# A graph network on one core: the self product of the last layer moves from the dense stage into two edge stages

**Profile.** How to read it: one execution, slowest core, us unless ns; L and a number is a source line. 1 busy time by engine, 2 the same in 40 slices (tenths; PEclk the granted TensorE clock), 3 DMA queues, 4 the chain that set the end, 5 groups by cost and what they waited for, 6 DMA issues and landing times. The chain is left out here.

```text
span 4377.3 us, 71616 instructions
## 1 busy us (share of the span) xinstructions
PE 3601.5 (82%) x19261; PEld 2511.9 (57%) x19261; DVE 3148.9 (72%) x8009; ACT 2397.0 (55%) x5541; POOL 2900.9 (66%) x2636
## 2 busy tenths in 40 slices
PE   2999999999985888699987998775646567789997
PEld 2788788888863555455554554553325455445554
DVE  4899999999965999699992332554655445689996
ACT  2788888888855888466662222443333334334443
POOL 2777777777746888566646442776767777665555
PEclk9999999999997999899998998777887668899998
DMA  2677775555532343455546663664545444444443
GB/s 58 174 195 190 188 199 199 192 198 190 197 145 89 110 115 99 138 179 182 180 151 208 185 185 115 205 196 151 149 127 181 142 140 141 160 74 83 80 85 40
DMA packets 362382, 658.57 MB, mean 150 GB/s; under 512 B 75406, under 2 KB 139587, under 8 KB 362236
## 3 DMA queue, kind: packets, MB, share of 16 engines
q1 hardware_dynamic: 220876, 453.63, 32.6%
q0 software_dynamic: 91968, 113.47, 13.8%
q10 hardware_dynamic: 49392, 89.94, 5.6%
HBM read 300.04 MB, written 359.48 MB: 151 GB/s over the span
## 5 line engine op out<-in xcount | busy, mean ns | idle before, releaser
L1393 POOL DMA_INDIRECT sage_rows<-table,kept_src_rows x392 | 383.0, 977 | 285.1 <-issue 111.0
L1393 POOL DMA_INDIRECT gcn_rows<-table,kept_src_rows x392 | 390.7, 997 | 138.8 <-issue 118.8
L2064 POOL DMA_INDIRECT out_x<-relational_total,relational_add_row x196 | 315.3, 1609 | 219.9 <-DMA out_x<-relational_total,relational_add_row 156.1
L712 PE MATMUL dense_bank<-dense_w_lr,dense_g_f 128*128 128x128 f32 (+1 forms) x3136 | 368.8, 276 | 9.4 <-ACT dense_g_f L783 7.6
L712 PEld LDWEIGHTS dense_bank<-dense_w_lr,dense_g_f 128*128 128x128 f32 (+1 forms) x3136 | 359.9, 193 | 10.9 <-ACT dense_g_f L783 8.6
L2140 ACT ACTIVATE relational_weighed<-relational_low,relational_coef 128x128 f32<-128x128 f32 x784 | 218.9, 376 | 198.6 <-PE relational_low L2105 198.6
L319 ACT ACTIVATE dense_h<-dense_xr,dense_norm_shift,dense_norm_scale 128x128 f32<-128x128 f32 (+1 forms) x784 | 311.3, 481 | 1.1 <-DVE dense_norm_shift L296 1.1
L1422 DVE TENSOR_TENSOR_SCAN sage_sums<-run_mask,sage_sums,sage_bank 128x512 f32<-128x512 f32 (+1 forms) x98 | 125.4, 1280 | 227.2 <-PE sage_bank L336 223.6
L336 PE MATMUL gcn_bank<-gcn_ident,gcn_rows 128*128 128x128 f32 x392 | 80.2, 341 | 230.9 <-DVE gcn_rows L1410 230.8
L909 POOL DMA_INDIRECT row_of_node<-kept_slot_rows,kept_put_rows x196 | 195.1, 996 | 107.8 <-DVE dense_rate_b L842 57.9
L1143 POOL DMA_INDIRECT attend_src<-table,kept_src_ids x196 | 212.3, 1083 | 48.7 <-issue 47.2
(11 more groups left out here) (294 smaller groups left out, 10387.3 us busy)
## 6 DMA issues: line engine op xcount, KB each, us to landing
table<-dense_h SPq DMA_DIRECT2D x144, 512.0 KB
table<-dense_tab SPq DMA_DIRECT2D x144, 512.0 KB
attend_x_row<-slots_x_rows SPq DMA_DIRECT2D x98, 256.0 KB, 2.9
table<-attend_row SPq DMA_DIRECT2D x98, 256.0 KB
sage_x_f<-slots_x_f SPq DMA_DIRECT2D x98, 256.0 KB, 3.5
table<-sage_row ACTq DMA_DIRECT2D x98, 256.0 KB
slots_x_f<-sage_next_x ACTq DMA_DIRECT2D x98, 256.0 KB
gcn_own<-table SPq DMA_DIRECT2D x98, 256.0 KB, 3.0
```

The costliest lines, as they stand in the source:

```text
L712: ins = pe.matmul(bank[u][:wd, j, :], g[:, j, :wd], w_lr[:, c, side * D:(side + 1) * D], start=(c == 0), stop=(c == 1))
L1393: pl.indirect_dma_start(self.rows[u][:, t, :], None, self.table, bass.IndirectOffsetOnAxis(ap=self.idx[:, self.ph.down(i, u), t:t + 1], ax ...
L2064: pl.indirect_dma_start(out, bass.IndirectOffsetOnAxis(ap=add_row[u][:, t:t + 1], axis=0), total[u][:, t, :], None, compute_op=ALU.add).th ...
```

**Starting point.**

| what | value |
|---|---|
| time, median of 3 runs | 4391.72 us (4389.66 to 4394.9) |
| profiled execution | 4379.48 us, span 4377.3 us |
| TensorE busy | 3601.5 us (82%) |
| VectorE busy | 3148.9 us (72%) |
| ScalarE busy | 2397.0 us (55%) |
| GpSimd busy | 2900.9 us (66%) |
| DMA | 658.57 MB, mean 150 GB/s |

**Computes.**

```python
h = relu(layernorm(x)); x = x + L0_gnn(h)      # attention, two layers
h = relu(layernorm(x)); x = x + L1_gnn(h)      # SAGE, 128 -> 256 -> 128
h = relu(layernorm(x)); x = x + L2_gnn(h)      # GCN, two layers
h = relu(layernorm(x)); x = x + L3_gnn(h)      # relational:
#   out = h @ w_self.T
#   out = out.at[row].add(message per edge type)
```

**Patch.** The dense stage now ends with the third addition: it keeps the fourth scale and shift of every row on the chip and stores the row itself to a new array `last_x`. A new class, `SelfProduct`, loads these rows again, normalises, turns, multiplies by `w_self`, adds and stores to `out`. `sage_out` does this for one half of the 50,000 rows and `gcn_hidden` for the other, one piece of 512 rows beside each group of edges. Some steps of TensorE and ScalarE in the dense stage get another place in the order.

```diff
 # dense_chain, SyncE
-                elif k == 465:
-                    store(7, out_ready[u].at(i), last[u], i, u, wd)
+                elif k == 374:
+                    store(7, x_ready[u].at(i, 3), xr[u], i, u, wd)
 # dense_chain, TensorE
-                elif k == 280:
+                elif k == 271:
                     pe.wait_ge(*g3_ready[u].at(i, 1))
...
-                elif k == 297:
+                elif k == 282:
...
-                elif k == 456:
-                    pe.wait_ge(*t5_ready[u].at(i))
-                    pe.wait_ge(*h4_ready[u].at(i))
-                    turn_rows(u, wd).then_inc(turned[u].sem, 1)
-                elif k == 472:
-                    pe.wait_ge(*h_ready[u].at(i, 4))
-                    tokens(bank[u], h_f[u], w_self[:, :], wd).then_inc(self_mm[u].sem, 1)
 # dense_chain, ScalarE
-                elif k == 489:
-                    features(u, 4, i, wd, ACT.Relu)
 # dense_chain, VectorE
-                elif k == 443:
-                    dve.wait_ge(*stored[4][u].done(i))
-                    norm.vector_apply(dve, u, i, 3, h[u], xr[u], wd).then_inc(h4_ready[u].sem, 1)
-                elif k == 495:
-                    dve.wait_ge(*self_mm[u].at(i))
-                    dve.wait_ge(*stored[7][u].before(i))
-                    add(last, u, xr[u][:wd, :, :], wd).then_inc(out_ready[u].sem, 1)
...
+class SelfProduct:
+    def __init__(self, ph, s, out, kept, half):
...
+        self.x, self.h = ph.shared("self_x", [P, T, D]), ph.shared("self_h", [P, T, D])
+        self.h_f = ph.shared("self_h_f", [P, T, P])
...
+    def load(self, sp, u, i):
+        sp.wait_ge(*self.stored[u].before(i))
+        self.ph.stand(sp)
+        sp.dma_start(self.x[u][:self.width(u, i), :, :], self.rows(self.of, u, i)).then_inc(self.x_in[u].sem, 16)
+
+    def normalise(self, act, u, i):
...
+        for j in range(T):
+            ins = act.activation(self.h[u][:wd, j, :], self.x[u][:wd, j, :], ACT.Relu,
...
+    def add(self, dve, u, i, bank):
+        wd = self.width(u, i)
+        dve.wait_ge(*self.mm[u].at(i))
+        dve.tensor_tensor(self.x[u][:wd, :, :], bank[:wd, :, :], self.x[u][:wd, :, :], ALU.add
+                          ).then_inc(self.out_ready[u].sem, 1)
+
+    def store(self, act, u, i):
+        act.wait_ge(*self.out_ready[u].at(i))
+        act.dma_start(self.rows(self.to, u, i), self.x[u][:self.width(u, i), :, :]).then_inc(self.stored[u].sem, 16)
...
 # sage_out, SyncE: one_group
                 sp.dma_start(flat(x_f[u][:, :, :]), group_of(s["x_f"], g)).then_inc(x_in[u].sem, 16)
+                own.load(sp, u, i)
 # gcn_hidden, SyncE
-            ph.each_group(sp, lambda i, u: ga.load_own(sp, u, i))
+            def one_group(i, u):
+                ga.load_own(sp, u, i)
+                own.load(sp, u, i)
+
+            ph.each_group(sp, one_group)
 # sage_out and gcn_hidden: ScalarE at k == 5 own.normalise, TensorE at k == 7 own.turn,
 # VectorE (sage_out) or ScalarE (gcn_hidden) at k == 8 the eviction, TensorE at k == 9 own.product,
 # VectorE at k == 10 own.add, ScalarE at k == 11 own.store
```

**Effect.** New time over old: 1.091, so slower.

The changed kernel takes 4790.84 us (median of 4 runs, 4786.39 to 4797.73) against 4391.46 us for the kernel before in the same runs: ratio 1.091, 95% interval 1.0891 to 1.0929. The forecast was 4505 us, with a range up to 4620.

The account below looks back on a forecast made before the run. It took TensorE to bound the dense stage, GpSimd's gathers the edge stages before the change and waits the second after it: 4392 - 122 + 185 + 65 = 4520, with a shorter dense drain 4505 us, range 4390 to 4620.

Parts of the forecast that it names:

- The ring sets the pace of the second edge stage: In `gcn_hidden`, waits from load to store and back take about 9 us per group instead of 5.1, some 185 us more.
- The store's landing, estimated at 3 us: In the second edge stage's chain of waits, the self product's store lands like a load, taken as 3.0 us.
- The first edge stage closes the ring for six groups in eight, 65 us: In `sage_out`, the order of chains makes six groups in eight wait likewise: about 6.5 us per group, 65 us more.
- the new work fits by busy time: In both edge stages, GpSimd's gathers set 5.1 us per group and engines have room for the added self product.
- TensorE limits the dense stage, so what it loses is time saved, 122 us and 15 us of drain: Dense stage: TensorE, 99.78 us of 100 busy, loses work; 2.5 us per group over 49 groups saves 122, plus shorter drain.
- GpSimd keeps part of the saving through its own work: Dense stage: overlap and GpSimd's own 76 us of 100 leave 2.5 of the 3.1 us per group as saving.
- the 137 us: The forecast shortening of the dense stretch, up to the first `attend_over`.
- The way to the other side, stores that land early enough to keep the ring below the gathers' pace: Edge stages: only the dense saving and some 20 us of contention count, about 4290 us; chance of faster 0.15.

**Why the prediction had the right direction and the wrong size.**

The main cause of the outcome is a ring of waits in the second edge stage, `gcn_hidden`: a chain in which each step waits for the one before it and the first step of the next round for the last. That stage takes 273.4 of the 406.9 us between the two traces, and cutting the ring gave 229.4 of them back. SyncE's load of the self product's rows waits for the store of the self product four groups earlier, and the next gather group's own load stands behind it in SyncE's order; VectorE needs that own load before it reaches the addition that the next store waits for. The stage went from 5.09 to 10.48 us per group. With SyncE issuing the gather group's loads four groups ahead in both edge stages, and all else kept, it fell to 5.72 us, and the kernel from 4790.84 to 4516.97 us.

Point by point:

- *The ring sets the pace of the second edge stage.* Right in its path and shown, but too short. The forecast put it at about 9 us, 185 us in all (its own figures give 191). Half of the passages of the ring measure just that, 8.91 us on average. What was left out is TensorE's order: in the other half the self product of an older group stands behind the turn of the newly scaled rows, and the addition behind the product. Those took 13.33 us on average, 3.08 of the 4.42 us more between VectorE's sum and its addition and 1.01 before ScalarE issued the store, and the stage became 10.48 us per group. This term was 88 us too small. The store's landing, estimated at 3 us, was about 2.15 us here (end of its issue at 3402.44 to the next load at 3404.59). The Trainium skill, "DMA: Bandwidth & Descriptors", Anatomy of one DMA, puts the fixed part of a transfer that GpSimd issues at about 2.0 us, most of it the receipt of the write; the store here is issued by ScalarE, and its 2.15 us, with the transfer of its rows in it, is of that order.
- *The first edge stage closes the ring for six groups in eight, 65 us.* The direction held, the size did not: 102.8 us, 7.01 us per group where 6.5 were forecast, a figure for which no working was given. With the gather group's loads taken out from behind the self product's only 37.8 us came back (6.24 us per group), so about 65 us have another cause, for which the forecast had no term: it said that the new work fits by busy time. With those loads moved no engine is busy all the time there (TensorE, the busiest, 201.5 us of 260), but SyncE's load of the self product's rows still waits for a store, and ScalarE for that load (66.7 us of 260). Whether a ring through ScalarE or the added work costs the 65 us stays open.
- *TensorE limits the dense stage, so what it loses is time saved, 122 us and 15 us of drain.* This is the step that failed worst: the stretch became 22.1 us longer, a miss of 159 us. TensorE was 99.78 us of 100 busy before the change, and it did lose the work. But a full engine only says that no other limit is longer, not how far below it the next one lies. Two rings through in-order queues lay right there. One goes from GpSimd's bias addition over a held VectorE shift and two ScalarE normalisations to GpSimd's next bias addition. The other goes from TensorE's product over three VectorE additions in a fixed order back to TensorE. The dense pace was 24.39 us per group before and 24.80 after. Moving three GpSimd transfers out of the first ring gave 24.52 us, taking one VectorE addition ahead gave 25.00, both gave 23.10 us and a dense stretch 89.6 us shorter than the changed kernel's. With TensorE's and ScalarE's old order put back the pace was 24.73 us, so the re-made order alone is not the cause. What makes the pace 0.41 us slower than before the change was not isolated.
- *GpSimd keeps part of the saving through its own work.* Partly right: its own work and issue gaps come to about 22 us per group (24.8 less a wait of 2.86), which is near the one period of 22.67 us seen with both rings cut. In the changed kernel it was not GpSimd's work, though, but its place in a ring that took the saving. With both rings cut the dense stretch is 67.5 us shorter than before the change, so with these two rings gone about half of the 137 us came.
- *The way to the other side, stores that land early enough to keep the ring below the gathers' pace,* did not come. The landing of about 2.15 us is a small part of a ring whose shortest passage took 8.33 us.

Added up: the miss of 286 us against 4505 is 159 from the dense stage, 88 and 38 from the two edge stages, less than 10 from the stages that were not touched, and the rest is that the profiled pair differs by 406.9 us and the medians by 399.4.

**What to carry to other kernels.**

A load that waits for a store must not stand ahead of a load that others wait for on the same queue: here it turned a prefetch of eight groups into a ring with two transfers in it, and 5.09 us per group into 10.48. Before counting freed time of a full engine as saved, walk the in-order queues for rings of nearly the same length, and look at which engine starts idling in the changed stage; if cutting one ring moves little, look for its twin before dropping the theory. Where work is added to a stage, follow each new wait through every engine's order, as the long passages of the ring (13.33 us against 8.91) came mostly from an instruction that merely stood behind another.

**What the runs showed of the hardware.**

A tiny VectorE operation can last as long as a large GpSimd one. With three of GpSimd's transfers per group issued later in the dense stage, VectorE runs beside two GpSimd additions (timeline of that run):

```profile
1005.92 2.37 POOL L898 TENSOR_TENSOR dense_xr<-dense_xr,dense_rate_b 128x1024 f32<-128x1024 f32 x1 [3.36 <-ACT dense_h L326]
1008.25 2.37 POOL L898 TENSOR_TENSOR dense_xr<-dense_x_in,dense_b_s 128x1024 f32<-128x1024 f32 x1
...
1006.41 1.64 DVE L280 BATCH_NORM_STATS2 dense_norm_stats<-dense_xr 128x6 f32<-128x128 f32 x8
...
1008.32 2.33 DVE L285 TENSOR_TENSOR dense_norm_part<-dense_norm_stats 128x8 f32<-128x8 f32 x1
1010.69 0.17 DVE L287 SCALAR_TENSOR_TENSOR dense_norm_part<-dense_norm_part 128x8 f32<-128x8 f32 x1
```

The operation on 128x8 elements takes 2.33 us while GpSimd adds and ends with it (1010.65 against 1010.62); without GpSimd the same line takes 0.16 or 0.17 us. The statistics, which read one operand, run beside a GpSimd addition at their usual pace, 1.64 us for eight. The Trainium skill, "SBUF — State Buffer", Who interferes with whom, says that a VectorE instruction with two inputs in SBUF contends with a GpSimd instruction that reads SBUF, and one with a single input outside the 2-port modes does not; the trace agrees on both.

TensorE's granted clock was 0.72 in a window of the changed `gcn_hidden` in which it was busy 47.71 us of 100, between its two levels (1.2 and 2.4 GHz), and 0.97 in one of the same stage with the ring cut and TensorE busy 72.84 us, near the upper one. Busy time alone does not go along with it: in `sage_out` the clock was 0.68 with 78.58 us busy before the change and 0.80 with 66.30 us after. The records of the product with `W2` in `gcn_hidden` took 421 ns at the median in the changed kernel and 275 ns both before the change and with the ring cut, so some of the work that was waited for was longer as well; how much of the ring that makes was not separated.
